# Value projection and dummy matmuls reordered in a one-launch decoder layer on 8 cores

### Which function is being tuned?

```python
x = layernorm(x + autocorrelation(x))      # lags along the 512 features, by DFT: 6 best lags, softmax, mixture
x = layernorm(x + cross_attention(x, ctx)) # 16 heads of 96, 4 key/value heads; keys = 64 of ctx + 64 of x
x = layernorm(x + ffn(x))                  # gated SiLU, tied weights, rank-2 additions

def autocorrelation(x):
    f = rfft(x); corr = irfft(f * conj(f), n=L)
    weights, delay = top_k(corr, 6)
    return sum(softmax(weights)[k] * roll(x, -delay[k]) for k in range(6))

def cross_attention(latents, context):
    hidden = concatenate([context, latents], axis=1)
    q = latents @ Wq.T; k = hidden @ Wk.T; v = hidden @ Wv.T
    return softmax(q @ k.T / sqrt(96)) @ v @ Wo.T
```

### Which lines change?

Four edits. The dummy matmuls behind the correlation go from 14 to 11. Two of the four pieces of context keys of group 1 move ahead of the turns of the lag weights; the other two take the place between turns and spectrum, and leave the place behind the spectrum. ScalarE rounds the value weights (WVH) ahead of the copy of the even inverse part (EV) instead of behind the copy of the context keys. In `own_values` the products with the high rows come first for both pieces of `k`, and only the products with the low rows wait for X1L.

```diff
@@ own_values
                 for k in ks:
                     pe.matmul(vproj[:, 0:KV * HD], X1H[:, k, :], WVH[:, k, :], start=k == 0, stop=False)
                     pe.matmul(vproj[:, 0:KV * HD], X1H[:, k, :], WVL[:, k, :], start=False, stop=False)
+                for k in ks:
+                    pe.wait_ge(x1_lo, 1)
                     ins = pe.matmul(vproj[:, 0:KV * HD], X1L[:, k, :], WVH[:, k, :], start=False, stop=k == KD - 1)
@@ tensor, behind the correlation
-            keep_busy(vproj, 14)
+            keep_busy(vproj, 11)
             pe.wait_ge(loaded["ctx"], 16)
             pe.wait_ge(loaded["wk"], 16)
             context_keys(0, range(0, KD))
+            context_keys(1, range(0, 2))
 
             pe.wait_ge(loaded["eye"], 16)
             for part in range(2):
                 pe.wait_ge(wf_done, part + 1)
                 turn_pair(part, WF, wt_ps, (2 * part, 2 * part + 1))
-            context_keys(1, range(0, 2))
+            context_keys(1, range(2, KD))
             for part, read in ((0, wt_act), (1, wt_dve)):
                 pe.wait_ge(read, 1)
                 spectrum(wspec[part], WT, wspec_ps, part, read, 2)
-            context_keys(1, range(2, KD))
             context_keys(2, range(0, 2))
             pe.wait_ge(loaded["inv"], 16)
@@ tensor, own values
             pe.wait_ge(wv_hi, 1)
             pe.wait_ge(wv_lo, 2)
             pe.wait_ge(x1_hi, 1)
-            pe.wait_ge(x1_lo, 1)
+            pe.wait_ge(x1_hi, 1)
             own_values(range(0, 2))
             score(0)
@@ scalar
             load_table(1, ACT.Sqrt)
+            act.wait_ge(loaded["wv"], 16)
+            act.activation(WVH, WV, ACT.Copy).then_inc(wv_hi, 1)
             act.wait_ge(inv_ps, 2)
             act.activation(EV[:], inv_b[0][:, 0:HALF].rearrange("p (k r) -> p k r", k=2), ACT.Copy).then_inc(even_kept, 1)
             act.wait_ge(kc_ps, 1)
             heads_out(lambda p, m: KCC[p, m], kproj, kc_out)
-            act.wait_ge(loaded["wv"], 16)
-            act.activation(WVH, WV, ACT.Copy).then_inc(wv_hi, 1)
             root(0)
```

### What does the profiler show before the change?

The page is one execution under the profiler, slowest core; times in us unless marked ns, Lnnn a source line. Parts: engine busy times, 40 slices in busy tenths (PEclk is TensorE's granted clock), DMA queues, the critical chain, the costliest instruction groups (busy, mean ns, idle before and its releaser), DMA issues.

```text
span 77.9 us, 1497 instructions; the slowest of 8 cores (76.5 to 77.9 us)
## 1 busy us (share of the span) xinstructions
PE 68.9 (89%) x552; PEld 56.9 (73%) x552; DVE 41.4 (53%) x114; ACT 46.7 (60%) x117; POOL 32.0 (41%) x21
## 2 busy tenths in 40 slices
PE   3998998999999989999989999999999999998000
PEld 1357747999579979989979977778854999986000
DVE  1030398392672951146066728665037837899860
ACT  6133664906959349779997799990004786876100
POOL 6700000010009960982954927999930003940000
PEclk9999999999999999999999999999999999999965
DMA  1889998999999999858999998300000000000004
GB/s 12 244 127 303 283 349 289 340 328 334 316 338 319 372 335 345 315 115 316 407 323 235 224 175 261 147 0 0 8 0 0 0 0 0 0 0 0 0 0 135
DMA packets 4002, 14.20 MB, mean 182 GB/s; under 512 B 924, under 2 KB 1820, under 8 KB 3740
## 3 DMA queue, kind: packets, MB, share of 16 engines
q1 hardware_dynamic: 3852, 13.98, 58.6%
q10 hardware_dynamic: 144, 0.13, 0.5%
HBM read 13.79 MB, written 0.26 MB: 180 GB/s over the span
## 4 chain that ended last, share of the span: by engine, by line
PE 49%; DVE 19%; ACT 8%; DMA 7%; POOL 6%; issue 4%; SPq 2%; DVEq 0%; POOLq 0%
PE bank L366 11%; DMA CT<-in_ctab 7%; PE bank L239 7%; PE bank L459 5%; PE bank L339 4%; PE bank L268 3%; PE bank L223 2%; POOL WKVR L681 2%; POOL WKVR L678 2%; PE bank L310 2%; PE bank L361 2%; PE bank L348 2%; ACT bank L606 2%; ACT WOH L588 2%; PE bank L463 2%
## 5 line engine op out<-in xcount | busy, mean ns | idle before, releaser
L689 POOL TENSOR_TENSOR WOL<-WO,WOH 128x1536 fp32r<-128x1536 f32 x4 | 13.8, 3460 | 8.5 <-ACT WOH L588 8.5
L262 PE MATMUL bank<-BUSY 128*128 128x512 bf16 x29 | 8.5, 449 | 1.2 <-DVE BUSY L745 1.2
L239 PE MATMUL bank<-XT,WQ 128*128 128x128 f32 x72 | 8.5, 275 | 0.0
L239 PEld LDWEIGHTS bank<-XT,WQ 128*128 128x128 f32 x72 | 8.3, 192 | 0.0
L517 ACT ACT_TABLE_LOAD x6 | 7.7, 1283 | 0.8 <-PEq L991 0.7
L701 POOL TENSOR_TENSOR PA<-Hb,A 128x344 f32<-128x344 f32 x3 | 3.6, 1225 | 8.2 <-DVE Hb L912 8.2
L262 PEld LDWEIGHTS bank<-BUSY 128*128 128x128 bf16 x29 | 3.0, 110 | 5.1 <-issue 1.9
L693 POOL TENSOR_TENSOR W13L<-W,WKVR 128x688 fp32r<-128x688 f32 (+1 forms) x2 | 6.3, 3154 | 0.1
L588 ACT ACTIVATE WOH<-WO 128x1536 fp32r<-128x1536 f32 x4 | 5.9, 1484 | 0.1
L606 ACT ACTIVATE bank<-bank,nb 128x128 f32<-128x128 f32 x16 | 5.4, 338 | 0.9 <-DVE nb L818 0.9
L818 DVE TENSOR_REDUCE nb<-bank 128x4 f32<-128x512 f32 x4 | 2.8, 692 | 5.5 <-PE bank L339 5.5
(11 more groups left out here) (175 smaller groups left out, 173.5 us busy)
## 6 DMA issues: line engine op xcount, KB each, us to landing
WQ<-in_wqT SPq DMA_DIRECT2D x4, 768.0 KB, 13.7
WO<-in_woT SPq DMA_DIRECT2D x4, 768.0 KB, 20.8
W<-in_w SPq DMA_DIRECT2D x1, 1376.0 KB, 7.2
A<-in_a SPq DMA_DIRECT2D x1, 1376.0 KB, 14.5
WKV<-in_wkT SPq DMA_DIRECT2D x1, 768.0 KB, 7.9
WKV<-in_wvT SPq DMA_DIRECT2D x1, 768.0 KB, 10.6
W<-in_w2T SPq DMA_DIRECT2D x1, 768.0 KB, 9.6
IT<-in_inv SPq DMA_DIRECT2D x1, 512.0 KB, 9.3
```

The source lines that it names most:

```text
L239: ins = pe.matmul(dst[:, m * P:(m + 1) * P], wts[:, k, m * P:(m + 1) * P], act[:, k, :], start=i == 0, stop=i == KD - 1)
L262: pe.matmul(dst[:], BUSY[:, 0:P], BUSY[:], start=True, stop=True)
L689: pool.tensor_tensor(WOL[:, v], WO[:, v], WOH[:, v].bitcast(F32), ALU.subtract).then_inc(wo_lo, 1)
```

### What were the times without the change?

| | value |
|---|---|
| time, median of 3 runs | 80.27 us (79.79 to 81.22) |
| time of the profiled execution | 79.64 us |
| its span on the slowest core | 77.9 us (all cores 76.5 to 77.9) |
| TensorE busy | 68.9 us, 89% of the span |
| VectorE, ScalarE, GpSimd busy | 41.4, 46.7, 32.0 us |
| granted TensorE clock of the core | 0.979 |
| chain that ended last, by engine | PE 49%, DVE 19%, ACT 8%, DMA 7%, POOL 6% |

### What was predicted before the run?

The prediction took a chain mostly through TensorE to bound the kernel where the change acts. Gains of 0.5 us from the keys and 0.3 us from the own values, 0.8 us in all, led to 79.5 us, range 78.7 to 80.4 us.

### What happened to the run time?

Run time went down by 0.73%.

The kernel after takes 79.58 us (median of 22 runs, 78.96 us the lowest) against 80.0 us for the kernel before (22 runs). These medians differ by 0.42 us. The ratio is 0.9927, with a 95% interval of 0.9899 to 0.9955; it compares the means of the executions that lie within 1.5% of the fastest one of their kernel, 80.00 us before (19 of them) and 79.41 us after (18). By it the kernel after is 0.58 us faster, between 0.36 and 0.81 us.

What follows compares the result with a forecast made beforehand.

Steps and rivals of the forecast that it cites:

- the likeliest outcome within 2%: Whole kernel: time within 2% of before, chance 0.84, against 0.11 for faster and 0.05 for slower by over 2%.
- Keys ahead of the inverse: TensorE between spectrum and inverse: context keys hold up the chain by about 0.6 us; moving half away gains 0.5 us.
- Own values: TensorE at the own values: four products with high rows cover the wait for X1L, gaining 0.3 us.
- ScalarE's copy of the output weights WO: ScalarE, close behind the own values: this copy, 1.49 us, may keep 0.2 us of the gain there.
- Zeros: TensorE before the turns: three dummy matmuls less, about 0.65 us, against two keys more, about 0.5 us, so no cost.
- Rounded value weights: ScalarE ahead of EV: rounding takes some 1.5 us, fills an idle 2.53 us and should end before EV is due.
- late value weights: Strongest opposing case: weights land late on a slow core, holding back EV and X1T by over a microsecond, giving 81.1 us.
- the move ahead of the turns: TensorE before the turns: keys moved forward cost nothing, as TensorE still reaches the turns, starting at 13.15 us, before their input.

### Why was the prediction right, and which terms were off?

The prediction, 79.5 us (78.7 to 80.4) with the likeliest outcome within 2%, held: 79.58 us, 0.58 us faster (ratio 0.9927, 0.9899 to 0.9955). That the number is this close is in part luck, as told below the causes. The main cause is the wait for the low parts of the rows, X1L, ahead of the own values, which the products with high parts now cover. With this order alone, the stretch from the first product of X1N (the normed rows) to the copy of the second queries fell from 8.69 to 8.15 us, 0.54 us, on every core whose granted clock was 0.97 or more; such cores are called undisturbed here. The second cause is the two key pieces that no longer stand ahead of the inverse transform: with these moves alone the stretch from the lag weights to X1N fell from 12.22 to 11.91 us, 0.31 us. Both gains are still there at the scaling of the last norm.

The forecast was 0.5 us from the keys and 0.3 us from the own values, 0.8 us in all, taken off a median of 80.27 us over three executions. Both terms had the right mechanism and sign, and both sizes were wrong, in opposite directions, so that their sum came within 0.05 us of the 0.85 us that each core gained. The whole gained 0.2 us less than forecast, and the median of the kernel before over 22 executions is 80.0 us, 0.27 us lower than the starting point: these two errors largely cancel in the 79.5 us as well.

- **Keys ahead of the inverse: forecast 0.5 us, measured 0.31 us.** The prediction said that context keys held up the inverse transform by about 0.6 us and that half of them less would give back 0.5 us. It took the start of the inverse from the chain of waits, 17.26 us, against the end of its input PR at 16.56 us. The first inverse record of the timeline starts at 17.10 us, so the delay was 0.54 us. Of this, the hand-over from VectorE to TensorE stays: after the change the inverse starts 0.15 us behind PR's end. That leaves 0.39 us. The two parts of the inverse then start 1.41 us apart instead of 1.34 us, which takes back another 0.07 us.
- **Own values: forecast 0.3 us, measured 0.54 us.** The prediction said that the products with high rows would cover a wait for X1L of 0.3 us. They do cover all of it, and the wait was longer. The mis-sized term is the "0.30" that the row of the first own product gives as idle time. It counts from the modelled end of the last key product. But matmuls overlap: measured from start to start, the own values began 3.17 us behind the first product of the keys before (28.59 less 25.42 us) and 2.62 us after (28.43 less 25.81 us), 0.55 us less. The Trainium skill says in "Perfetto Trace Analysis", section "Tensor Engine Instruction (MATMUL, LD_WEIGHTS)", that the profiler estimates the end of a TensorE instruction, from its size and a delay, rather than observing it. This trace is in line with that: records of 0.33 to 0.35 us for products of 384 columns start only 0.17 to 0.19 us apart.
- **ScalarE's copy of the output weights WO: forecast to keep 0.2 us of the gain, measured nothing.** It ends right before the exponentials (31.57 against 31.59 us), and the first exponential starts 6.40 us behind X1N instead of 6.74 us, 0.34 us sooner where TensorE gained 0.55 us. But the exponentials do not decide what comes next. The second queries do, on TensorE, and ScalarE still sat idle for 0.23 us before it copied them; that idle time had been 0.45 us.
- **Zeros: forecast free, and free, but the cut was not needed.** Three dummy matmuls less were to make room for the two moved keys. With 14 dummy matmuls and the keys moved, the turns still start 0.57 us behind the start of the lag weights, and from them to X1N it takes at most 0.09 us longer.
- **Rounded value weights: forecast harmless and without a gain of its own, and so measured.** With the rounding put back behind the copy of the context keys both stretches stay at 11.91 and 8.15 us, as with the rounding early. GpSimd takes the low weights only behind the scaling of the norm's diagonal, and so started 1.8 us after the rounding even in its late place (22.87 against 21.04 us). The prediction feared that late value weights would hold back EV, the copy of the even half of the inverse, and with it the first sum X1T, for over a microsecond. The late landing did occur: on the slowest core the weights landed 1.17 us after ScalarE was free for them, and EV started 2.07 us behind PR where it took 1.74 us on a core that was not held. That delay of 0.33 us cost nothing, since X1T starts 2.70 us behind PR on all eight cores: it is the odd half of the inverse that it waits for. Weights so late that EV would come behind that half are in no trace here.

Each core that found its transfers in time thus gained 0.85 us (0.31 and 0.54) between the lag weights and the end, more than the 0.58 us (0.36 to 0.81) of the whole. One thing that takes part of it back is shown on single cores, and the prediction, which called the move ahead of the turns free, did not name it: the keys ahead of the turns put two more products behind the transfer of the key weights. In the five profiles with both moves or the keys alone, 3 of 36 undisturbed cores came to the turns 0.6 to 0.9 us late for this reason (in the old order it was 1 of 20, and 0.3 us). In two of them that core was the longest of the undisturbed ones, at 78.4 and 78.5 us. With that transfer issued behind two others, so that TensorE waited for it, the new order was 0.13 us longer, from the first key product to X1N, instead of 0.31 us shorter. In the profile of the kernel after no core came late to the turns. How often such a core sets the time, and whether this closes the gap of 0.27 us or chance in the transfers' ends does, stays open: the lag weights of the latest core started at 12.70 us in one profile of before and at 13.28 us in one of after, which is as much as the whole gain.

### What carries over to other kernels?

Size a wait on TensorE from start to start of matmuls, against the same distance where nothing is waited for; the idle time of a row counts from modelled ends and was short by almost half here (0.30 against 0.55 us), and the start in the chain of waits was late by 0.16 us. A product split into high and low parts should take the parts that exist first: that order was worth 0.54 us for no cost. Work moved ahead of a critical step as filling is free only as long as the transfer that it needs is in time, on the slowest core; look at the cores where that transfer came last before calling the place free.

### What was not expected of the hardware?

In one execution after the change the lag weights started at 11.71 us on one core and at 13.28 us on another. The difference was there before: the first product that reads the table CT started at 6.91 and at 8.49 us, and on the later core the trace shows it waiting 1.70 us for that table's transfer. The stretches behind the lag weights agreed to 0.03 us over most undisturbed cores of all profiles, and to 0.1 us over the rest, wherever no transfer was waited for. So a gain of 0.3 us can be read from such stretches, where 22 timed executions of each kernel leave an interval 0.45 us wide.
